# Two-layer RGCN with residual LayerNorm: summing matrix from two tile sources behind the moments, and two earlier places for ScalarE copies

**Profiler page.** The page is one execution under the profiler, slowest core; times in us unless marked ns, Lnnn a source line. Parts: engine busy times, 40 slices in busy tenths (PEclk is TensorE's granted clock), DMA queues, the critical chain, the costliest instruction groups (busy, mean ns, idle before and its releaser), DMA issues.

```text
span 3016.1 us, 54490 instructions
## 1 busy us (share of the span) xinstructions
PE 2611.0 (87%) x14642; PEld 2091.4 (69%) x14642; DVE 2562.6 (85%) x5226; ACT 1597.8 (53%) x3558; POOL 1817.4 (60%) x1630
## 2 busy tenths in 40 slices
PE   0279999999999999999999999978888888888887
PEld 0068777777777777777777777856666666666665
DVE  5858888888888888888888888878888888888887
ACT  0056666666666666666666666633333333333333
POOL 3766566566666665665566666656666666666664
PEclk9889999999999999999999999989999999999999
DMA  5435444444444444444444444444444444444331
GB/s 93 126 109 163 158 157 154 153 153 153 153 153 157 156 157 158 157 154 153 153 153 153 153 157 157 161 125 126 128 128 128 127 126 125 126 124 120 115 108 55
DMA packets 231130, 419.77 MB, mean 139 GB/s; under 512 B 48596, under 2 KB 153172, under 8 KB 230716
## 3 DMA queue, kind: packets, MB, share of 16 engines
q1 hardware_dynamic: 176300, 315.35, 32.3%
q0 software_dynamic: 51200, 94.10, 10.4%
q10 hardware_dynamic: 3584, 9.83, 1.2%
HBM read 248.41 MB, written 181.85 MB: 143 GB/s over the span
## 4 chain that ended last, share of the span: by engine, by line
PE 42%; DVE 26%; issue 18%; ACT 7%; POOL 3%; DMA 3%; DVEq 1%; SPq 0%; ACTq 0%; POOLq 0%
PE psum L1132 12%; PE psum L1165 7%; DVE st_d L850 6%; PE psum L1028 5%; PE psum L1013 5%; DVE ht_lo L829 4%; DVE work L894 4%; DVE work L888 4%; PE psum L1156 3%; DVE work L839 3%; ACT work L658 2%; DVE mv_d L860 2%; POOL onehot L453 2%; ACT sd_d L573 2%; ACT ht_hi L557 2%
## 5 line engine op out<-in xcount | busy, mean ns | idle before, releaser
L481 POOL TENSOR_TENSOR xt_lo<-work,xt_hi 128x512 fp32r<-128x512 f32 x392 | 507.6, 1295 | 562.7 <-ACT xt_hi L569 562.6
L888 DVE SCALAR_TENSOR_TENSOR work<-work,psum 128x1024 f32<-128x1024 f32 x400 | 486.3, 1216 | 11.2 <-issue 11.1
L894 DVE TENSOR_REDUCE work<-work 128x256 f32<-128x1024 f32 x400 | 486.4, 1216 | 7.0
L1028 PE MATMUL psum<-root_hi,ht_hi 128*128 128x256 f32 x1568 | 441.1, 281 | 0.0
L1028 PE MATMUL psum<-root_hi,ht_lo 128*128 128x256 f32 x1568 | 441.1, 281 | 0.0
L1028 PE MATMUL psum<-root_lo,ht_hi 128*128 128x256 f32 x1568 | 440.7, 281 | 0.0
L579 ACT ACTIVATE work<-work,nb_d,rs_d 128x256 f32<-128x256 f32 (+1 forms) x784 | 408.2, 598 | 1.4 <-DVE nb_d L868 1.3
L1132 PE MATMUL psum<-root_sb,work 128*128 128x256 f32 x1600 | 380.4, 381 | 0.8 <-ACT work L648 0.8
L829 DVE SCALAR_TENSOR_TENSOR ht_lo<-psum,ht_hi 128x512 fp32r<-128x512 f32 x392 | 267.1, 681 | 103.1 <-ACT ht_hi L557 102.9
L876 DVE TENSOR_SCALAR work<-iota_sb,start_sb,inv_sb 128x128 f32<-128x128 f32 x400 | 321.1, 803 | 35.3 <-DVE st_d L850 26.3
L473 POOL DMA_INDIRECT out_y<-work,first_dst x200 | 204.2, 1021 | 213.1 <-ACT work L677 212.5
(11 more groups left out here) (122 smaller groups left out, 5538.4 us busy)
## 6 DMA issues: line engine op xcount, KB each, us to landing
work<-in_x SPq DMA_DIRECT2D x195, 512.0 KB, 3.8
out_y<-work SPq DMA_DIRECT2D x195, 512.0 KB, 3.3
src_rows<-work SPq DMA_DIRECT2D x200, 128.0 KB, 2.9
agg<-work SPq DMA_DIRECT2D x200, 128.0 KB, 3.2
work<-src_rows SPq DMA_DIRECT2D x200, 128.0 KB, 2.1
work<-agg SPq DMA_DIRECT2D x200, 128.0 KB, 2.1
trow<-typ_slots ACTq DMA_DIRECT2D x31, 240.0 KB, 2.9
work<-in_x,src_sb POOLq DMA_INDIRECT x200, 4.2
```

The costliest lines, as they stand in the source:

```text
L481: nc.gpsimd.tensor_tensor(xt_lo[:, b, k, 0:4 * m], xt[:, k, 0:4 * m], xt_hi[:, b, k, 0:4 * m].bitcast(F32), ALU.subtract).then_inc(xt_spli ...
L888: nc.vector.scalar_tensor_tensor(out_ap, four, scalar, w_ap, op, ALU.mult).then_inc(e.prod, 1)
L894: nc.vector.tensor_reduce(msg[:, b, :].rearrange("p (b o) -> p o b", o=4), prod[:, b, :].rearrange("p (o b i) -> p o b i", o=4, i=4), AX.X ...
L1028: last = nc.tensor.matmul(psum[0:m, ZB, a * D:(a + 1) * D], part[:, j, t * m:(t + 1) * m], root[:, j, :], start=False, stop=(a == 1 and j ...
```

**Timings so far.**

| | before |
|---|---|
| median of 3 runs | 3017.42 us (3016.82 to 3024.27) |
| profiled execution, its own time | 3018.01 us |
| its span | 3016.1 us |
| TensorE, VectorE, ScalarE, GpSimd busy | 87%, 85%, 53%, 60% of the span |
| stage one, 300 to 1900 us | 172 steps, 9.30 us each; TensorE busy 1501.62 us, VectorE 1408.22 us |
| stage two, 2050 to 2950 us | 182 chunks, 4.95 us each; TensorE busy 791.62 us, VectorE 775.86 us |
| `smat` (L876), mean of one | 1394 ns in stage one, 315 ns in stage two |
| four moments (L860) of a group | 0.36 us in a row |
| `low_h` (L829) waiting for `relu` (L557) | 0.36 to 0.37 us in each step of stage one |
| VectorE's second statistics (L850) end, the step shown below | 1504.50 us |
| root of the deviation (L573) to the second `xt_lo` pass (L481), that step | starts at 1506.42 and 1507.76 us |
| `nb_d` from two small SBUF tiles (L868) | median 164 ns, longest 582 ns |
| `nb_e`, the same for stage two (L983) | 158 to 163 ns |

**Reference program.**

```python
def rgcn_layer(x, src, dst, edge_type, W, root, bias):
    xj = x[src]
    out0 = x @ root + bias
    def body(out, inputs):
        r, Wr = inputs
        mask = (edge_type == r).astype(x.dtype)
        s = jax.ops.segment_sum(xj * mask[:, None], dst, num_segments=N)
        cnt = jax.ops.segment_sum(mask, dst, num_segments=N)
        h = s / jnp.maximum(cnt, 1.0)[:, None]
        hb = h.reshape(N, 64, 4)
        return (out + jnp.einsum('nbi,bio->nbo', hb, Wr).reshape(N, d), None)
...
h = jax.nn.relu(rgcn_layer(x, src, dst, edge_type, W1, root1, bias1))
z = rgcn_layer(h, src, dst, edge_type, W2, root2, bias2)
y = layernorm(x + z)     # mean and variance over the 256 columns, eps 1e-5
```

**Modification.** In stage one VectorE does the moments ahead of `smat`, with a memset of a single element in `gate` before them. `smat` is no longer a tensor_scalar (one tile, two columns as scalars) but a scalar_tensor_tensor whose second source is the column `inv_sb`, broadcast over 128 columns; both stages use it. In stage one ScalarE does the first `relu` ahead of the carry rows; in stage two it does the carry rows ahead of the copy of the transposed rows.

```diff
+        gate = sb("gate", [1, 1])
...
             def step(n):
                 g1, g3 = n.plus(1), n.plus(3)
+                if not past(g1):
+                    relu(g1, 0, size(g1))
                 carry_rows(n)
                 if not past(g1):
-                    relu(g1, 0, size(g1))
                     relu(g1, 1, size(g1))
                 aggregate_copy(n)
...
-            p_slots(act, ((6, p_normalise), (0, p_tx_copy), (2, p_carry), (4, p_deviation), (1, p_t2_copy)))
+            p_slots(act, ((6, p_normalise), (2, p_carry), (0, p_tx_copy), (4, p_deviation), (1, p_t2_copy)))
...
                 if g.at >= 1:
                     dve.wait_ge(nb_done, g.n)
+                nc.vector.memset(gate[:, :], 0.0)
...
-                nc.vector.tensor_scalar(smat[:, b, :], reach[:, :], col(start_sb, n.n), col(inv_sb, n.n),
-                                        ALU.is_ge, ALU.mult).then_inc(e.smat, 1)
+                nc.vector.scalar_tensor_tensor(smat[:, b, :], reach[:, :], col(start_sb, n.n),
+                                               col(inv_sb, n.n).broadcast_to([P, P]), ALU.is_ge,
+                                               ALU.mult).then_inc(e.smat, 1)
...
                     before_moments(n)
+                    moments(n, size(n))
                 if not past_chunks(n1):
                     suffix_matrix(ea, n1)
                 if live:
-                    moments(n, size(n))
                     scales(n, size(n))
```

**Effect.** The edit saved 7.7% of the run time.

| | before | after |
|---|---|---|
| median | 3019.49 us (4 runs, 3016.82 to 3024.27) | 2786.52 us (4 runs, 2781.68 to 2791.05) |
| ratio | | 0.9227, 95% interval 0.9204 to 0.9249 |
| span of the profiled execution | 3016.1 us | 2779.9 us |
| first `rs_e` of stage two starts (stage one is over) | 2034.1 us | 1867.2 us |
| from there to the last `rs_e` | 973.7 us | 904.4 us |

The kernel became 233 us faster, 7.7%. In the two profiled executions 167 us of it lie in stage one and 69 us in stage two. The forecast was 2980 us.

What follows compares the result with a forecast made beforehand. The prediction took VectorE to set stage one's step, with `smat` still losing to GpSimd's pass. It summed 3017 + 70 (stage one) - 100 (stage two) = 2987, put at 2980 us, range 2765 to 3020.

Steps and rivals of the forecast that it cites:

- rival: Stage one: `smat` wins against GpSimd's pass, steps fall to 8.4 to 8.5 us, time about 2770 us; 35% for it or a mixture.
- Stage one bound by VectorE, and `smat` held by GpSimd's pass: Stage one: VectorE sets the step; `smat` ends only with GpSimd's `xt_lo` pass, after 1.45 us, against 0.35 us alone.
- The new form does not escape: Stage one: `smat` with two SBUF sources is still held by GpSimd's pass unless it starts clearly ahead.
- The failed step: Stage one: `smat` starts at 1504.65 to 1504.75, level with GpSimd's pass, is expected to lose and end near 1506.1.
- 0.07 us ahead was too late: Stage one: bound from one step before the change, where `smat` started 0.07 us ahead of GpSimd's pass and was held.
- The earlier relu, credited with 0.25 us: Stage one: `low_h` can follow ScalarE's second relu directly, so the statistics end 0.25 us sooner, at 1504.25.
- The price of a won race: Stage one: if `smat` wins, steps fall to TensorE's 8.4 to 8.5 us, 150 us less.
- The price of a lost race: Stage one: the second pass holds `nb_d` to 1507.4; the step grows from 9.18 to about 9.5 us, some 70 us more.
- Stage two, 100 us off: Stage two: TensorE's 119.9 us wait for carry rows goes, VectorE needs about 4.33 of 4.95 us; 100 us taken off.

**Why the prediction missed the size: the race that it gave up was won.**

The forecast was 2980 us by a loss in stage one and a gain in stage two; 2786.52 us was measured, a change six times as large as the forecast one (233 us against 39). The main cause is that VectorE's `smat` instruction (it makes the 128x128 summing matrix), which a pass of GpSimd had held to about 1.4 us in nearly every step of stage one, now gets ahead of that pass and takes 0.32 us; stage one became 167 us shorter. One reordering does this by itself: with ScalarE's first relu ahead of the carry rows and nothing else changed, the kernel took 180 us less than before. The remaining 69 us are the order of two ScalarE copies in stage two. The prediction had this outcome as a rival, at about 2770 us and with 35% for it or a mixture, and put its own forecast on the other side.

**Stage one bound by VectorE, and `smat` held by GpSimd's pass: right.** Before, `smat` lasted over 0.5 us in 177 of 185 steps, ending with GpSimd's pass over `xt_lo` (the subtraction that makes the low halves); after, in none of 194. The Trainium skill, "SBUF — State Buffer", section "Who interferes with whom", says that a VectorE instruction in a 2-port mode, or with two SBUF inputs against a GpSimd instruction that reads SBUF, contends with GpSimd for ports that the two share, and that the order of issue decides who blocks. The traces agree on both sides: held `smat` ended with the pass, after 1.45 us in the kernel before, and where it went first the pass took up to 1.44 instead of 1.30 us. Whether the old form, a tensor_scalar, ran in such a mode is not shown by any run.

**The new form does not escape: right.** In the kernel before with the new form alone, `smat` was held in 45 of 194 steps, 44 of them starting 0.15 to 0.17 us behind the pass.

**The failed step: "at 1504.65 to 1504.75: again level with the pass. I expect it to lose."** The start was forecast nearly right. Counted from the end of ScalarE's second relu, on which the statistics wait, `smat` was put at 1.75 to 1.85 us. In the kernel after it started at 1.72 us in most steps, as it followed the end of the statistics by 0.33 us (1509.46 to 1509.79) instead of 0.4 to 0.5, and at 1.83 us in about one of four. The pass started at 1.82 or 1.88 us, so the leads were 0.10 to 0.11 us in 134 steps and 0.04 to 0.05 us in 45. Wrong was who wins at such a lead: `smat` won all of them, also the 45 that were as level as forecast. The bound "0.07 us ahead was too late" was carried over from one place and one form to another. It holds for a tensor_scalar that starts right behind VectorE's wait for its statistics: held in all 132 steps with 0.06 to 0.09 us of lead. The new form in that same place was free in all 45 steps with 0.06 to 0.08 us, and the tensor_scalar right behind the moments was free from 0.05 us on, in all steps but one. A race that is decided in hundredths of a microsecond was called from one row.

**The earlier relu, credited with 0.25 us: the right size, and undervalued.** The forecast used it only to place `smat` behind the moments. It is enough by itself for what stage one gained: with that order alone, the old form and the old place kept, `smat` led by 0.17 to 0.29 us, was held in no step, and the kernel took 2842.66 us, 180 us less than before (ratio 0.9415, 0.9397 to 0.9432). Before, ScalarE's first relu stood behind carry rows that had to wait for VectorE's sum; VectorE then waited 0.37 us for that relu, and its second `low_h` started 0.27 us behind the second relu, where 0.03 us was left with the new order. The pass kept its distance to that relu (1.82 or 1.88 us), so nearly all of these 0.24 us became lead: `smat` came 1.75 or 2.05 us behind the relu before, and 1.53 or 1.70 us then. The place alone gave 61 us (2962.18 us) and the form alone 127 us (2897.42 us). The three do not add up, as each acts mostly on the same race: with all but the form changed the kernel took 2793.95 us (ratio 0.9239, 0.9222 to 0.9256), the same within the intervals as the whole change (0.9227). On top of the earlier relu, place and form brought nothing that shows: in the profiled executions stage one was over at 1856.6 us with the relu order alone and at 1867.2 us with all.

**The price of a won race, put at steps of 8.4 to 8.5 us and 150 us: nearly right.** The step fell from 9.30 to 8.38 us and stage one by 167 us, where TensorE now sets it: from 300 to 1700 us it was busy 1395.40 of 1400 us. No row of the kernel before gave that size (TensorE was busy 1501.62 us in 172 steps there, 8.73 us each). VectorE's `nb_d` (the small scaling instruction behind `smat`, with two SBUF sources) is now held to the end of the first pass (0.84 us, where it took 0.16), which costs nothing as TensorE is then the limit. That the rival's 2770 us came within 17 us of the measured time is in part luck: stage one gave 17 us more than its 150, and stage two 31 us less than its 100.

**The price of a lost race, `nb_d` held by the second pass too and a step of 9.5 us: a real state, about rightly priced.** It was seen in 45 of 194 steps with the place alone changed (`smat` 1.42 us, `nb_d` 1.23 us in one of them), with 9.66 us to the next `smat` (median). In the kernel after it came in no step. The 70 us made of it were too high, even so: 196 steps of 0.32 us are 63 us, and the 9.18 us that they are counted from is the median step (9.19 us), while the mean was 9.30 us, which leaves 39 us. With the place alone `smat` was also held by itself in 97 steps, and the next one came after 8.46 us (median), against 9.19 us before: moments that stand ahead of `smat` are not delayed by it, so the place gains something without winning the race.

**Stage two, 100 us off: right cause, size too large.** With the copy of the transposed rows put back ahead of the carry rows, the kernel took 2867.54 us and stage two's stretch was 972.0 us, as before (973.7 us); with the carry rows first it was 904.4 us. That is 68 to 69 us. TensorE's wait per chunk fell only from 0.60 us to 0.26 us in the mean (119.9 and 52.1 us over 200 chunks), as VectorE becomes the limit. The forecast had put its need at 4.33 us; its busy time before was 4.26 us per chunk (775.86 us over 182), but the chunk takes 4.54 us, with 0.29 us idle ahead of the sum of the hidden rows, behind the statistics. In this row of the kernel after that idle time stands in brackets:

```profile
2408.00 0.69 DVE L943 TENSOR_TENSOR work<-psum,work 128x512 f32<-128x512 f32 x1 [0.29 <-DVE st_e L969]
```

**What stays open.** Why an instruction directly behind the moments tips earlier than the same one behind a wait wasn't tried. Nor was the gate left out. Form and place together were not run without the earlier relu, and the two ScalarE orders not without the VectorE edits; the last would take about 2774 us if their gains add up (2842.66 less the 69 us of stage two, an estimate). What the changed kernel would take with `smat` held in every step was not measured: the run that was to show it put a memset of 0.48 us between moments and `smat`, took 2897.59 us, and in most steps delayed the pass instead.

**What to carry to other kernels.**

When an instruction always ends with another engine's, read the distance of their starts in every step, not in one, and move whatever delays the start: here one ScalarE instruction, which stood one place too low in its list, was worth 180 us of 3023, where changing the held instruction itself gave 127 us. When a margin is within a tenth of a microsecond, as the 0.04 to 0.11 us here, a forecast should give both outcomes about the same chance, and put a price on each. Several edits that win the same race are not a sum (180, 127 and 61 us alone, and 167 us of stage one together): measure each alone on the kernel before.

**What the runs showed of the hardware.**

- Which of two instructions goes first is not told by the recorded start alone. Behind VectorE's wait for its statistics, the tensor_scalar of 128x128 lost to the GpSimd pass with leads of 0.06 to 0.09 us (132 of 132) and won from 0.17 us on; the scalar_tensor_tensor won with 0.06 to 0.08 us (45 of 45). Behind the four moments the tensor_scalar lost up to 0.04 us and won from 0.05 us (only the place changed), with one loss at 0.05 us where all but the form was changed.
- A VectorE memset of 1x512 that began 0.03 us behind the recorded start of the pass went with two passes of 3.07 instead of 2.7 us; where it began 0.08 us behind, the passes took 2.71 us. Its own length was 485 ns each time, so it was never itself held. That the memset is the cause is argued, not shown: no run has it without `smat` behind it.
- `nb_e`, with two small SBUF sources, stayed at 158 to 163 ns in stage two of the kernels before and after, where GpSimd was busy issuing indirect transfers for 62% of the time (553.73 of 900 us before). In four of the other kernels one `nb_e` of 200 took longer, up to 235 ns.
